# Moving the first two rounds of attention weight loads behind the modulation loads in GpSimd's queue

### Which function is being tuned?

```python
mod = (_silu(c) @ wmod).reshape(8, 6, 1, -1)
sa, ca, ga, sb, cb, gb = (mod[:, i] for i in range(6))
ga = (2 * (ga >= 0) - 1) * jnp.maximum(jnp.abs(ga), 0.25)   # gb likewise
h = _layernorm(x) * (1 + ca) + sa
x = x + ga * attn(h, Wq, Wk, Wv, Wo, rel_emb)   # 16 heads of 64, causal, relative bias
h = _layernorm(x) * (1 + cb) + sb
x = x + gb * ffn(h)                             # ternary weights, x rounded to 8 bits
```

### Which lines change?

The two calls that load the weight tiles of head pairs 0 and 1 (48 transfers issued by GpSimd) move from ahead of the layer norm to behind the two calls that load and multiply `wm` groups 1 and 2. Nothing else is changed.

```diff
@@ -444,9 +444,6 @@
                                           128 * d:128 * (d + 1)]),
                                writes=[f"{wname}:{wb}"], dma=True)
 
-            wload(0)
-            wload(1)
-
             for t in range(NT):
                 ln_stats(t)
             ln_batch()
@@ -477,6 +474,8 @@
 
             mod_group(1)
             mod_group(2)
+            wload(0)
+            wload(1)
 
             def load_row(offs, deps):
                 sq.add("scalar", lambda e, offs=offs: e.dma_start(
```

### What did one profiled run look like?

How to read it: one execution, slowest core, us unless ns; L and a number is a source line. 1 busy time by engine, 2 the same in 40 slices (tenths; PEclk the granted TensorE clock), 3 DMA queues, 4 the chain that set the end, 5 groups by cost and what they waited for, 6 DMA issues and landing times.

```text
span 1315.6 us, 16520 instructions; the slowest of 8 cores (1297.4 to 1315.6 us)
## 1 busy us (share of the span) xinstructions
PE 783.8 (60%) x3885; PEld 316.0 (24%) x3885; DVE 544.1 (41%) x1309; ACT 426.6 (32%) x849; POOL 133.6 (10%) x230
## 2 busy tenths in 40 slices
PE   0550463317787887978878887888488300111198
PEld 0000220004343333433333333332133000000043
DVE  0007660023334243332433334243388357555567
ACT  0000320010664635456363654637200201333300
POOL 1102210110111112011121110000000022000000
PEclk9875555558898888978889798887799655555589
DMA  8661127642101111011110200000000000000023
GB/s 261 148 162 19 15 83 245 204 92 43 12 9 29 12 25 14 8 29 11 27 14 7 31 8 18 1 18 1 17 1 1 15 18 0 0 0 0 1 102 155
DMA packets 47923, 61.12 MB, mean 46 GB/s; under 512 B 33389, under 2 KB 38573, under 8 KB 44760
## 3 DMA queue, kind: packets, MB, share of 16 engines
q0 software_dynamic: 31200, 25.20, 10.1%
q1 hardware_dynamic: 13102, 24.85, 6.4%
q10 hardware_dynamic: 3530, 10.02, 2.7%
HBM read 58.31 MB, written 10.14 MB: 52 GB/s over the span
## 4 chain that ended last, share of the span: by engine, by line
PE 49%; DVE 22%; DMA 13%; issue 9%; ACT 5%; DVEq 1%; ACTq 1%; SPq 0%; POOLq 0%
PE p_o L731 16%; PE p_s L623 9%; PE p_s L692 7%; PE p_v L651 5%; PE p_f L949 4%; DMA swm<-wm 4%; DMA srep<-dtaus 3%; PE p_mod L404 2%; DVE soT L601 2%; DMA sx<-x 2%; DVE stats6b L267 2%; PE p_v L657 2%; DVE swf L874 2%; DVE stats6b L264 2%; ACT sPt L707 2%
## 5 line engine op out<-in xcount | busy, mean ns | idle before, releaser
L707 ACT ACTIVATE sPt<-p_s 128x512 bf16<-128x512 f32 (+3 forms) x640 | 297.3, 534 | 244.1 <-PE p_s L692 242.0
L731 PE MATMUL p_o<-sPt,sv 128*65 128x512 bf16 (+3 forms) x640 | 227.9, 405 | 96.0 <-DVE soT L765 36.8
L662 DVE CAST sv<-p_v 128x128 bf16<-128x128 f32 x128 | 37.7, 295 | 234.1 <-PE p_v L657 233.2
L925 PE MATMUL p_tr<-sid,sy 128*128 128x128 bf16 x128 | 24.8, 270 | 179.8 <-DVE sy L920 160.6
L692 PE MATMUL p_s<-sqt,skt 64*128 64x512 bf16 (+3 forms) x640 | 125.3, 402 | 7.1 <-DVE skt L630 7.1
L731 PEld LDWEIGHTS p_o<-sPt,sv 128*65 128x65 bf16 x640 | 66.0, 116 | 220.8 <-issue 211.1
L404 PE MATMUL p_mod<-swm,scsil 128*1 128x512 f32 x128 | 67.1, 680 | 71.2 <-DMA swm<-wm 62.4
L651 PE MATMUL p_v<-swv,shT 128*128 128x128 bf16 x1024 | 85.4, 231 | 0.2 <-DVE sv L662 0.2
L794 PE MATMUL p_s<-swo,soT 128*128 128x512 bf16 x256 | 62.3, 387 | 24.1 <-DVE soT L601 15.6
L715 DVE TENSOR_TENSOR sPt<-sPt,sE 128x240 bf16<-128x240 bf16 (+1 forms) x256 | 60.7, 265 | 38.4 <-ACT sPt L707 34.9
L651 PEld LDWEIGHTS p_v<-swv,shT 128*128 128x128 bf16 x1024 | 72.1, 104 | 15.3 <-issue 7.7
(11 more groups left out here) (102 smaller groups left out, 779.7 us busy)
## 6 DMA issues: line engine op xcount, KB each, us to landing
swm<-wm POOLq DMA_DIRECT2D x16, 1024.0 KB, 6.7
sx<-x SPq DMA_DIRECT2D x16, 512.0 KB
swm<-wm ACTq DMA_DIRECT2D x8, 1024.0 KB
out<-sx SPq DMA_DIRECT2D x16, 512.0 KB
srbt<-dsumB SPq DMA_DIRECT2D x16, 256.0 KB
swq<-wq POOLq DMA_DIRECT2D x64, 32.0 KB, 2.1
swk<-wk POOLq DMA_DIRECT2D x64, 32.0 KB, 2.1
swv<-wv POOLq DMA_DIRECT2D x64, 32.0 KB, 2.1
```

The lines of the kernel that those rows point to most:

```text
L662: sq.add("vector", lambda e, t=t, vb=vb, pv=pv: e.tensor_copy(sv4[:, vb, t, :, 0:64], pv[:].rearrange("p (g c) -> p g c", c=64)), reads=[p ...
L707: hb=hb: e.activation(sPt[:, sl, hb, qoff:512], pb[:, qoff:512], AF.Exp, bias=EXPB, scale=F1),
L731: sl=sl, nkt=nkt, vb=vb: e.matmul(p_o2[hb][:, qoff:512], sv[:, vb, kt, 65 * hb:65 * hb + 65], sPt[:, sl, hb, qoff:512], start=(kt == 0), s ...
```

### What were the times without the change?

| | before |
|---|---|
| median time | 1310.03 us (1309.67 to 1310.38, 2 runs) |
| profiled execution, its own time | 1317.44 us |
| its span (core 3) | 1315.6 us; cores 1297.4 to 1315.6 us |
| mean granted TensorE clock | 0.765 on core 3 |
| PE busy | 783.8 us (60%) |
| DVE busy | 544.1 us (41%) |
| ACT busy | 426.6 us (32%) |
| POOL busy | 133.6 us (10%) |

### What was expected?

The prediction took GpSimd's in-order issue stream as the wall, with late value weights stalling TensorE by 54 us (37 and 17). Its sum was 1310 + 54 - 3 + 2 = 1363 us, range 1347 to 1378.

### Faster or slower?

New time over old: 1.0585, so slower.

| | before | after |
|---|---|---|
| median time | 1311.93 us (10 runs) | 1390.30 us (12 runs) |
| ratio to before | | 1.0585, 95% interval 1.0557 to 1.0613 |
| profiled execution, its own time | 1317.44 us | 1388.31 us |
| its span | 1315.6 us (core 3) | 1386.4 us (core 1) |
| spans of all cores | 1297.4 to 1315.6 us | 1373.0 to 1386.4 us |

The change made the kernel 5.85% slower, about 77 us. The ratio and its interval leave out the runs in which the cores of one die ran at a lower clock.

The account below looks back on a forecast made before the run.

Parts of the forecast that it names:

- the first three tiles: GpSimd stream after the `wm` loads: q0 by 281, k0 by 300, v0 by 319 us, just in time.
- a wait of 37 us for the value weights of pair 1: TensorE needs v1 at 340.30 us, in head pair 0; it lands near 377, so TensorE stalls about 37 us.
- 17 us more for pair 2: v2 lands near 465 us but is needed at 448 after the first stall: 17 us more, together 54.
- the length of the stream: GpSimd's transfers from 261.6 us: six weight groups, eight output-weight loads, three pair 2 tiles, ending with v2 near 465.
- The 48 moved pieces: Six weight groups of pairs 0 and 1, following each other from 261.6 us; v1 issued by 375, landing near 377.
- The eight output-weight loads (`swo`): Behind v1 in GpSimd's stream: about 31 us without the slow first one, to 406 us.
- The three tiles of pair 2: Behind the output-weight loads in GpSimd's stream: 3 x 19.2 us, so v2 lands near 465 us.
- 3 us gained in the early stages: Before attention: less weight traffic, `wm` tiles ready when transposes end, perhaps shorter table replication; estimated 3 us gained.
- 2 us for a slow restart: TensorE after a stall: restarts slowly, about 2 us lost.
- The way to the other side: Replication chain falls to its uncontended pace and the stall is hidden: 1290 us; chances: faster by over 2% 0.03, within 2% 0.06.

### Why was the prediction right on the cause and wrong on the size?

**The main cause.** GpSimd issues its transfers in order, and the eight 32 KB pieces of one weight tile (one head pair's query, key or value weights) each wait for the landing of the one before, 2.6 us apiece. Moved behind the modulation loads (`wm`), the stream reaches the value weights of head pair 2 at 483 us, and TensorE had used them at 411 us before: 72.1 us later, of which 1.3 were made up afterwards, so that the traces end 70.8 us apart. Of these, 67.2 us are TensorE waiting for value weights (`swv`) and 4.5 us its longer busy time. The proof: with the new order kept, but a tag for each piece so that they don't wait for each other, the kernel took 1315.56 us, 1.0012 (0.9984 to 1.0041) of before, against 1390.3 us for the changed kernel. The Trainium skill, page "DMA: Bandwidth & Descriptors", section "Anatomy of one DMA — SWDGE (gpsimd) path", gives about 2.0 us fixed for such a transfer, mostly its completion, plus its bytes at 436 GB/s. The trace agrees: a median of 2.1 us from issue to landing for 32 KB.

**Right: the direction, and two long waits that chain.** I forecast that the first three tiles would come just in time, then a wait of 37 us for the value weights of pair 1 and 17 us more for pair 2. Measured were 9.6, 28.3 and 29.2 us, at pairs 0, 1 and 2. The value weights of pair 0, forecast by 319, were used at 325.31, so they did not come just in time. The first value projection of pair 1 started 41.6 us later than before (forecast 37), that of pair 2 another 30.5 (forecast 17). The waits share one stream: with the value weights of pair 1 loaded before its other two tiles, the wait at pair 1 vanished, the one at pair 2 grew to 66.3 us, and the time stayed at 1391.63 us.

**Wrong: the length of the stream, by 18 us.** This is the step that failed: the price of the transfers in the stream. It alone put the measured time outside the range of 1347 to 1378 us: 18 us less would make the 1390 us 1372. I had the value weights of pair 2 land near 465 (the terms add up to 463 to 464); they landed at 483.
- The 48 moved pieces: forecast 113 us (261.6 to 375), measured 118.1. The first one took 4.99 us to land, beside the last `wm` tiles, and those after it, up to the start of attention, 2.0 to 2.6.
- The eight output-weight loads (`swo`): forecast 31 us, measured 33.5, of which 3.00 are a gap ahead of the next tile.
- The three tiles of pair 2: forecast 3 x 19.2 = 57.6 us, measured 69.2. This is the big miss. Gaps of 1.85 and 7.98 us stand ahead of the second and the third tile, which the tiles of the first stage don't have. The kernel before has the same two gaps, so the price of three tiles had to be read there (313.64 us to the landing near 382 of the last piece, issued at 380.03), not multiplied up from one tile of another stage. Its timeline of GpSimd:

```profile
313.64 0.53 POOL L441 DMA_DIRECT2D swq<-wq  x1 [19.23 <-PE p_s L623]
...
334.23 0.53 POOL L441 DMA_DIRECT2D swk<-wk  x1 [1.85 <-issue]
...
361.67 0.53 POOL L441 DMA_DIRECT2D swv<-wv  x1 [7.99 <-PE p_s L692]
```

The gaps fit the kernel's own helper. Ahead of a transfer that overwrites a buffer it gives GpSimd one wait instruction for every TensorE step that read the buffer, though the last one would do. Counted in the changed kernel's program, 51 waits stand ahead of the first tile of pair 2 (19 of them from the barrier between the stages), 32 ahead of the second, and 128, for 16 x 8 matmuls, ahead of the third. Against gaps of 3.00, 1.85 and 7.98 us that is 58 to 62 ns a wait, and all the waits ahead of the third tile were for steps that had ended over 100 us before. With a tag for each piece 17 waits stand ahead of the third tile, and its gap is 0.94 us:

```profile
335.97 4.42 POOL L441 DMA_DIRECT2D swv<-wv  x8 [0.94 <-PE p_o L730]
```

By this account 12.8 of the 18 us are waits that hold nothing back. It rests on the counts and these gaps; no run changed the number of waits alone.

**Wrong: 3 us gained in the early stages.** I forecast that the early stages would end 3 us sooner without the weight traffic. With the weight pieces gone, the first group of `wm` tiles did load somewhat faster, and the transposes ended 2.7 us earlier (190.3 against 193.0). But two 1 MB `wm` tiles now went out together with `x`, and the first tile of group 0 was issued at 40.53 in place of 36.43 us. And the chain of table replications, busy beside `wm` loads as before, ended at 234.4 against 235.0. The last `wm` tile was issued at 261.61 against 261.04 (259.11 to 261.61 in the four kernels with the new order). The run in the new order with a tag for each piece, 1.0012 of before, says the same: the move gives the early stages nothing clear of noise.

**Wrong by little: 2 us for a slow restart.** No row stood behind the 2 us that I added for a TensorE that restarts slowly after a stall. After the 29.2 us wait the granted clock was 0.87 of full speed from 483 to 540 us; in the same work before, 411 to 467 us, it was 0.85. So nothing is lost there. After the 9.6 us wait the value projections of pair 0 did run at the lower level (0.56 from 325 to 352 us), with a median of 311 ns for a matmul against 219 ns over the whole run; but they were followed by a wait for the stream, which swallowed it.

**The way to the other side did not open.** The rival forecast, a faster kernel at 1290 us, needed the chain of table replications near 3 us a step, and it stayed at 6.4 to 8.5 us for five of its eight steps; and it needed the stall to be hidden, where TensorE was busy for 0.0 of the 27 us up to 483.

**What stays unassigned.** The ratio says 77 us, the traces 71. The slowest core is another one in each trace, and the mean of the eight spans rose by 75 us (1306.2 to 1381.1). I have not followed the last few microseconds. Another 1.9 us of the miss are the base: the forecast started from 1310.03 us, and the kernel before has a median of 1311.93.

### What carries over to other kernels?

Before moving loads in an in-order stream, list the deadline of every transfer behind them and run the stream's clock forward: the last missed deadline sets the loss, and easing an earlier one gives nothing. Price a stretch of transfers by the same stretch of the same stage, gaps included, and look whether the transfers wait for one another by a shared tag. Here that wait, not bandwidth, was the cost: 15 to 22 GB/s moved while TensorE stood still, and with a tag for each piece the loss was gone. Count the wait instructions that a helper puts ahead of a transfer as well.

### What did the runs show of the hardware that was not expected?

- Letting transfers go out at once can cost more than it gives. With the loads in their early place and a tag for each piece the kernel took 1332.95 us, 1.0143 (1.0085 to 1.0201) of before. Of the 1 MB tiles that ScalarE issued, four on the chain of waits landed in 9.1, 10.0, 12.1 and 7.3 us there, and in 7.4, 6.7, 9.8 and 9.5 us where GpSimd kept one weight piece in flight at a time. The Trainium skill, page "DMA: Bandwidth & Descriptors", section "Issuing engines are not separate DMA queues", says that transfers of all issuing engines run on the same 16 engines and interleave. The first three landings agree; the fourth load, from 91.22 us on, came nearly 30 us after GpSimd had issued its last transfer of that stretch.
- Wait instructions of GpSimd whose condition has long been met still take time, by the counts above about 58 to 62 ns each: 128 of them fit the gap of 7.98 to 7.99 us before the third tile of pair 2. The gap stands in the kernel before, in the changed one, in the one with the value weights of pair 1 first and in the one with `swo` last, at 361.67, 462.74, 465.60 and 433.45 us. The profile names no cause for it in two of them, and in the other two a TensorE matmul that happened to end then.
- A 256 KB piece of `swo` landed in a median of 3.7 us. The fit in the Trainium skill, page "DMA: Bandwidth & Descriptors", section "Anatomy of one DMA — SWDGE (gpsimd) path", would give 2.6 us as an estimate from the bytes written. The measurement decides.
